# A GNN and expert layer on one core: VectorE's order of work in the experts, low halves of the columns first and the result one step later

### What does this kernel compute?

```python
    x = x + _L0_gnn_ref(_layernorm(x, axis=-1), src, dst, ...)
    x = x + _L0_ffn_ref(_layernorm(x, axis=-1)[None], ...)[0]

    # _L0_ffn_ref, T = 12500, D = 256, F = 1024, E = 8, C = ceil(1.25 * T / E)
    probs = jax.nn.softmax(x @ gate_w + gate_b, axis=-1)
    idx = jnp.argmax(probs, axis=-1)
    prb = jnp.take_along_axis(probs, idx[:, None], axis=1)[:, 0]
    ...
    kept = pos < C
    buf = jnp.zeros((E, C, D)).at[idx, pos_safe].set(x, mode='drop')
    hmid = relu(einsum('ecd,edf->ecf', buf, w1) + b1[:, None, :])
    ybuf = einsum('ecf,efd->ecd', hmid, w2) + b2[:, None, :]
    y = nan_to_num(ybuf[idx, pos_g] * (prb * kept)[:, None], ...)
```

### What does the change do?

VectorE's list of work in a step is put in another order: `low_columns` of the quad before comes first, ahead of `norm` and `meta`, and `finish` comes last and is that of the quad four back, not three. The start of a counter that `finish` compares with follows the lag.

```diff
-                guard_seen = counter(dve, "x_guard_seen", (R8 - 3) * 7 + 6)
+                guard_seen = counter(dve, "x_guard_seen", (R8 - 4) * 7 + 6)
...
-                walk(dve, [(take, 0), (norm, 0), (meta, 0), (split, 4), (finish, 3), (low_columns, 0)], NS, R8)
+                walk(dve, [(take, 0), (low_columns, 1), (norm, 0), (meta, 0), (split, 4), (finish, 4)], NS, R8)
```

### What did one profiled run look like?

The page is one execution under the profiler, slowest core; times in us unless marked ns, Lnnn a source line. Parts: engine busy times, 40 slices in busy tenths (PEclk is TensorE's granted clock), DMA queues, the critical chain, the costliest instruction groups (busy, mean ns, idle before and its releaser), DMA issues. The chain is left out here.

```text
span 2699.5 us, 35593 instructions
## 1 busy us (share of the span) xinstructions
PE 1831.5 (68%) x9315; PEld 1054.9 (39%) x9316; DVE 1381.7 (51%) x4363; ACT 912.8 (34%) x1518; POOL 1558.0 (58%) x1530
## 2 busy tenths in 40 slices
PE   0035546767758777576887766657664888989996
PEld 0012223333324344233444433324332655656664
DVE  7834544554444443334432213224664676858886
ACT  6811012323323332222321111102553555445543
POOL 1266665565565566556666556650444576847875
PEclk9977678878879998788898878778986999989998
DMA  6653335656668765566777423422662222140220
GB/s 226 227 190 108 107 90 173 207 178 207 213 188 265 233 214 178 179 220 197 239 248 263 152 84 88 125 76 77 213 195 88 87 85 77 52 127 25 89 90 21
DMA packets 228631, 411.84 MB, mean 153 GB/s; under 512 B 46469, under 2 KB 110299, under 8 KB 228406
## 3 DMA queue, kind: packets, MB, share of 16 engines
q1 hardware_dynamic: 164742, 243.58, 27.6%
q0 software_dynamic: 61520, 164.41, 19.8%
q10 hardware_dynamic: 2144, 1.05, 0.2%
HBM read 338.06 MB, written 75.06 MB: 153 GB/s over the span
## 5 line engine op out<-in xcount | busy, mean ns | idle before, releaser
L948 POOL DMA_INDIRECT space<-table,space x1083 | 1037.4, 958 | 700.8 <-issue 306.8
L1043 PE MATMUL e_sums<-space 128*128 128x256 f16 x1920 | 280.0, 309 | 170.5 <-issue 153.6
L1316 DVE SCALAR_TENSOR_TENSOR space<-e_sums,above,space 128x256 f32 (+1 forms) x141 | 68.2, 484 | 569.2 <-remote 360.8
L2007 POOL TENSOR_TENSOR space<-space 128x512 f16<-128x512 f32 x200 | 298.0, 1516 | 103.9 <-ACT space L2141 98.9
L1043 PEld LDWEIGHTS e_sums<-space 128*128 128x128 f16 x1920 | 213.4, 111 | 242.8 <-issue 190.4
L1117 PE MATMUL e_up<-e_hT,edge_weights 128*128 128x512 f32 x384 | 209.7, 682 | 100.0 <-ACT e_hT L1218 76.9
L2097 PE MATMUL x_down<-space 128*128 128x256 f16 x2208 | 255.3, 279 | 19.6 <-DVE space L2234 13.2
L1212 ACT ACTIVATE space<-e_tally 128x392 f32 (+1 forms) x193 | 105.0, 544 | 446.7 <-PE e_tally L1082 163.2
L2141 ACT ACTIVATE space<-x_up,b_two 128x512 f32<-128x512 f32 (+1 forms) x400 | 248.7, 692 | 15.3 <-PE x_up L2073 9.7
L2073 PE MATMUL x_up<-space 128*128 128x512 f16 (+1 forms) x1200 | 250.7, 368 | 3.6 <-ACT space L2141 3.3
L1082 PE MATMUL e_tally<-w2f 128*128 128x490 f16 x343 | 133.5, 466 | 161.7 <-DVE w2f L1371 114.8
(11 more groups left out here) (230 smaller groups left out, 2457.4 us busy)
## 6 DMA issues: line engine op xcount, KB each, us to landing
w1f<-table SPq DMA_DIRECT2D x490, 256.0 KB
counts<-in_x SPq DMA_DIRECT2D x48, 512.0 KB, 4.6
space<-table,space POOLq DMA_INDIRECT x1083
slot_rows<-space SPq DMA_DIRECT2D x64, 268.0 KB
space<-slot_rows SPq DMA_DIRECT2D x32, 536.0 KB, 7.2
table<-space SPq DMA_DIRECT2D x25, 512.0 KB, 2.9
out<-space SPq DMA_DIRECT2D x24, 512.0 KB
w1f<-in_w SPq DMA_DIRECT2D x8, 1024.0 KB, 5.2
```

The costliest lines, as they stand in the source:

```text
L948: pool.indirect_dma_start(got[:, r, t, :], None, table.rearrange("p h d -> (p h) d"), bass.IndirectOffsetOnAxis(ap=idx[:, h, first + t:fir ...
L1043: ins = nc.tensor.matmul(sums[:, 0, 0:D], hot[:, place, t, :], got[:, r, t, half * D:(half + 1) * D], start=(t == 0 and half == 0), stop=( ...
L2007: nc.gpsimd.tensor_tensor(midl[:, j % 2, c, :], midf[:, c % MB, :], midh[:, j % 2, c, :], ALU.subtract).then_inc(s_mlo, 1)
```

### How fast was the old version?

| what | before |
|---|---|
| median of three runs | 2695.91 us |
| profiled execution, its own time | 2701.57 us |
| its span | 2699.5 us, mean granted TensorE clock 0.864 |
| busy over the span | PE 68%, DVE 51%, ACT 34%, POOL 58% |
| PE busy from 2100 to 2200, 2400 to 2500, 2500 to 2600 us | 89.49, 99.58, 100.00 us |
| VectorE L2234, first operation of `finish` | x25, mean 1223 ns |
| VectorE L2181, one of four of `norm` | x120, mean 771 ns |
| VectorE L2203, `low_columns` | x31, mean 1215 ns |
| ScalarE L2120, `columns` | x30, mean 1024 ns |

### What happened to the run time?

Slower: a run takes 7.2% more time than it did.

The changed kernel takes 2892.49 us, median of 10 runs (2876.69 to 2901.36), against 2703.27 us for the kernel before beside it (10 runs). The ratio is 1.072, with a 95% interval of 1.0673 to 1.0766: 7.2% slower. The profiled execution took 2889.25 us, its span is 2887.3 us, and its mean granted TensorE clock is 0.843 (0.864 before).

What follows compares the result with a forecast made beforehand. TensorE was taken to set the experts' time. Additions near 195 us less some 39 to 47 removed gave about +150 us, a little less for overlapping stalls: forecast 2835 us, range 2770 to 2890 us.

Steps and rivals of the forecast that it cites:

- The main cause, as forecast: Experts' down product: its tile's read-out now comes behind meta and the split; additions near 195 us.
- What is removed: Experts: transposes' waits for normalized rows, 25.5 us, and at best 13.2 us of the down product's wait; some 39 to 47.
- the split steps: Steps splitting the next expert's weights: down product later, 7 steps at 13 to 15 us each, about 98 us.
- Wide steps without a split: Wide steps: down product starts 5.1 us later, as meta waits for exponentials; some 10 at 5 us, about 50 us.
- Passed-over up products: Columns, low columns, norm, short meta and read-out form an exposed chain, 6 to 7 us; some 8, about 50 us.
- stalls that might overlap: Waits added in the experts: stalls that partly overlap take a little off the net of about +150 us.
- The rival of the forecast: Exponentials early enough in most steps, only removed waits count, 2665 us; chance within 2% 0.09, faster by over 2% 0.03.

### Why was the prediction right in its direction and too small?

**The main cause, as forecast.** The change puts the read-out of the down tile, on which TensorE's next down product waits, behind `meta`, the small quantities of the newest quad, and behind the split of the next expert's weights. `meta` needs exponentials that ScalarE takes only behind the hidden layer. TensorE's idle time ahead of the down products went from 19.6 to 201.6 us. With the result put ahead of `meta` and the split, and all else of the change kept, the kernel took 2709.46 us, 0.66% above the kernel before, where the change costs 7.2%. This is shown, not only argued. In the experts' stage alone 33 of the 202 us stay in that kernel; at least in part they come from the result being a quad later, since VectorE there waits 28.4 us for rows whose loads wait for results, and had no such wait before.

**What is removed.** The forecast took off at most some 39 to 47 us, mostly the transposes' wait for the normalized rows. That wait fell from 25.5 to 4.6 us, but not for the reason given, that the rows now come ahead of the long result: their place in VectorE's order is the one they had. What the order and the waits show is that VectorE no longer stands in front of the result for the down product, 14 times and 69.9 us before, once and 0.2 us after. All idle time ahead of transposes in the experts fell from 34.3 to 17.1 us. With the 18.0 us of old gaps ahead of the down products, which are part of the new ones now, and 2.1 us more ahead of the up products, that comes to 33.1 us to take off, some 12 us less than the middle of the forecast's sum (195 less 150).

**What is added, wait by wait.** About 195 us were forecast and 201.6 us are there, but of the forecast's terms only the split steps came out near: they were put at 98 us and measured 93.9. Wide steps without a split were put at 50 us for ten, and nine of them make 38.0 us, 4.20 to 4.27 us each. Passed-over up products were put at 50 us for eight; there are five, one of them in a step with a split, and the other four make 20.9 us. Against that stand 48.8 us in four steps, each with the first down product behind a passed-over quad (one that holds no row), of which no more than the usual 5 us each was foreseen. There GpSimd's subtractions stand behind its scatter of the late result, ScalarE's hidden layer waits for them (up to 12.2 us), and the exponentials and `meta` come late by that. With `meta` taken for the quad before, these four waits fell from 48.8 to 15.7 us. With the scatter moved one quad later they stayed at 44.3 us, as one of VectorE's additions then took 10.2 us in place of 1.23 us ahead of three of the four, while GpSimd subtracted. The near match of the sum is in part two errors that cancel.

**The step that failed: the sum stopped at the waits.** The forecast priced a wait by its length alone, and took the matmuls as unchanged. They are not. A full down product that follows without a wait takes 10.64 us; behind a wait of 4.2 us it took 11.93 to 13.56 us. In the one that took 11.93 us the first 4 us ran at a mean granted clock of 0.67, and the rest at 1.00. Over the 25 down products the duration went from 256.8 to 291.0 us, 34.2 us in all. The same matmuls took 264.3 us in the kernel with the result put first, where 63.9 us of waits are left. The sum for the experts by the two traces is: 183.6 us more idle ahead of the down products (201.6 less 18.0, both by the gaps in the timeline), 34.2 us of lower clock, 17.2 us less ahead of the transposes, 2.1 us more ahead of the up products, about 203 us. The forecast had 150 us net. Of the 53 us between them the clock is 34, the removed waits 12, and the added waits 7.

**A second, smaller miss.** From those 150 us the forecast took off a little more, to 139 us above the kernel before, for stalls that might overlap. They don't: each is a stretch in which TensorE does nothing, and they add up. The measured time, 2892.49 us, lies just above the range that ended at 2890 us.

**The rest between the traces.** The experts take some 202 us longer from their first transposes to their last matmul, the whole span 188 us. The up products of the experts begin at 2098.52 us before and at 2084.36 us after. The work ahead of them is the same, and in the four other kernels that were run, which share it, this point lay at 2058.51, 2077.28, 2089.50 and 2093.09 us, so the 14 us are not put down to the change.

**The rival of the forecast** was that the exponentials come early enough in most steps. They did not: TensorE waited in all nine wide steps without a split, and VectorE waited for the exponentials 24 times.

**The name of the change.** The low columns come first only on paper. The last place of one step and the first place of the next are one place in VectorE's order, between the result and the norm. What changes is the lag of the result, from three quads to four.

### What carries over to other kernels?

An operation that frees a single tile for TensorE belongs right behind the product that fills it, and everything put ahead of it has to be followed to its own inputs on other engines: here a 1.2 us read-out came to stand behind a few small operations whose input another engine takes only after its longest piece of work. In a software pipeline the place of a piece of work in the list and its lag are one thing; write the sequence out around the loop's seam before asking what a reordering does. When a change adds waits to TensorE, price the slower clock after each of them from rows at either level, as well as the wait: here it was 34 us on top of 184.

### What did the runs show of the hardware that was not expected?

The clock falls behind a short wait. In the changed kernel the granted clock was 1.00 up to a wait of 4.20 us, 0.91 in it, and 0.67 in the first 4 us of the product behind it, then 1.00 again. Behind a wait of 13.77 us the numbers are 0.50 in the first 4.5 us and 0.96 after that:

```profile
2124.70:2138.48 13.78, 0.01 (x1) 0.03 (x1) 6.21 (x9) 7.47 (x10) 5.01 (x5) 0.57 0.00 0
2138.48:2143.00 4.52, 4.52 (x22) 3.13 (x23) 4.42 (x6) 0.00 (x0) 0.00 (x0) 0.50 0.00 0
2143.00:2151.60 8.60, 8.60 (x77) 7.56 (x76) 2.37 (x2) 0.00 (x0) 3.93 (x4) 0.96 0.14 48
```

So a longer wait costs the product behind it no more. A full down product took 12.5 us on average behind the nine waits of 4.2 us and 12.6 us behind the ten of 11.2 to 18.6 us, against 10.64 us without a wait. Around 3 us it went either way: one behind 3.19 us took 12.04 us here, and one behind 3.39 us took 10.64 us in the kernel with `meta` of the quad before.

GpSimd can hold VectorE up for a whole run of instructions, also when VectorE's instruction starts first. Besides the three additions of 10.2 us in the kernel with the scatter moved, there are eight multiplications of 9.7 to 10.7 us in the kernel with the result put first, where their like takes 1.23 us. Each lies over a run of eight subtractions on GpSimd. In this one GpSimd started first:

```profile
2452.13 8.94 POOL L2007 TENSOR_TENSOR space<-space 128x512 f16<-128x512 f32 x8
2452.44 9.72 DVE L2237 TENSOR_TENSOR space<-space,x_prob 128x1024 f32<-128x1024 f32 x1
```

An operation with one input in SBUF is held too. The second one of `meta`, 128x4, takes 0.15 to 0.16 us in 14 of its 32 runs in the changed kernel. In the other 18 it is longer, 0.91 to 1.00 us in the nine wide steps and up to 2.68 us elsewhere, and each time it ends within 0.03 us of the end of a subtraction on GpSimd. Two operations of the normalization, 0.41 us in the median, take 8.60 and 9.69 us in that kernel.

In the kernel before such pairs shared more evenly: the median of the addition L2243 was 2.06 us and the mean of GpSimd's subtraction 1516 ns, against 1.23 us and 1166 ns in the changed kernel, where the addition and the subtractions do not run at the same time. What decides between the two patterns was not tried.
